# A graph layer on one core: eight of 692 gathers become plain row copies issued by the sync engine

**Trace summary.** One profiled execution on the slowest core, in us unless ns is written; L12 is line 12 of the kernel. 1 busy time (PEld: TensorE's weight loads), 2 busy tenths in 40 slices (PEclk: granted clock), 3 DMA queues, 4 the chain that ended last, 5 costly groups with the idle time before them and its releaser, 6 DMA issues.

```text
span 941.2 us, 30681 instructions
## 1 busy us (share of the span) xinstructions
PE 845.5 (90%) x12714; PEld 721.3 (77%) x12714; DVE 780.1 (83%) x1149; ACT 344.1 (37%) x421; POOL 688.5 (73%) x712
## 2 busy tenths in 40 slices
PE   5589999999999989989999989989899899999964
PEld 4478888888877878777777778777777787877744
DVE  7788888888888888888888888888888888888845
ACT  4533333333333333333333333333333333333323
POOL 4677777777777777777777777777777777777752
PEclk9889999999999999999999999999999999999987
DMA  5422222222222222222222222222222222222212
GB/s 163 111 68 65 67 66 66 66 67 66 68 70 65 69 67 66 68 66 70 68 68 68 68 67 67 68 67 68 69 65 71 66 69 67 65 69 66 64 41 69
DMA packets 66043, 65.93 MB, mean 70 GB/s; under 512 B 29735, under 2 KB 54300, under 8 KB 65870
## 3 DMA queue, kind: packets, MB, share of 16 engines
q0 software_dynamic: 22144, 45.40, 18.7%
q1 hardware_dynamic: 43172, 17.86, 6.9%
q10 hardware_dynamic: 554, 0.20, 0.1%
HBM read 60.13 MB, written 3.27 MB: 67 GB/s over the span
## 4 chain that ended last, share of the span: by engine, by line
POOL 70%; issue 23%; DVE 2%; PE 2%; DMA 1%; ACT 1%; ACTq 0%; SPq 0%; DVEq 0%; POOLq 0%
POOL ring L301 70%; DVE norm L402 1%; DMA proj<-p_sb 0%; DVE stats L408 0%; DMA ring<-proj,src_sb 0%; DMA x_sb<-x 0%; PE ps L817 0%; PE ps L714 0%; DVE norm L648 0%; ACT ps L392 0%; PE ps L740 0%; PE ps L663 0%; PE ps L806 0%; PE ps L678 0%; DVE u_sb L653 0%
## 5 line engine op out<-in xcount | busy, mean ns | idle before, releaser
L301 POOL DMA_INDIRECT ring<-proj,src_sb x692 | 669.6, 968 | 214.9 <-issue 210.6
L703 PEld LDWEIGHTS ps<-p_parts,hot_t 128*128 128x128 bf16 x8550 | 487.9, 98 | 23.5 <-issue 0.7
L703 PE MATMUL ps<-p_parts,hot_t 128*128 128x128 bf16 x8550 | 497.1, 220 | 0.0
L714 PE MATMUL ps<-ring,ident 128*128 128x512 f32 x460 | 182.2, 519 | 61.9 <-DMA ring<-proj,src_sb 61.7
L358 ACT ACTIVATE low_sb<-ps 128x896 f32<-128x896 f32 (+1 forms) x116 | 105.8, 912 | 296.4 <-PE ps L714 296.4
L468 DVE TENSOR_TENSOR hot_t<-ps,node_of 128x3200 bf16<-128x3200 int16 x113 | 206.1, 1824 | 3.9
L524 DVE TENSOR_TENSOR t_low<-ps,t_middle 128x896 bf16<-128x896 f32 x114 | 124.5, 1092 | 82.3 <-ACT t_middle L366 82.3
L714 PEld LDWEIGHTS ps<-ring,ident 128*128 128x128 f32 x460 | 78.9, 191 | 134.6 <-DMA ring<-proj,src_sb 70.0
L516 DVE TENSOR_TENSOR ps<-ps,low_sb 128x896 f32<-128x896 f32 x114 | 125.1, 1098 | 52.1 <-ACT low_sb L358 49.3
L364 ACT CAST t_high<-ps 128x896 bf16<-128x896 f32 x114 | 103.2, 905 | 138.2 <-DVE ps L516 131.1
L366 ACT CAST t_middle<-ps 128x896 bf16<-128x896 f32 x114 | 103.2, 905 | 133.0 <-DVE ps L520 133.0
(11 more groups left out here) (66 smaller groups left out, 329.6 us busy)
## 6 DMA issues: line engine op xcount, KB each, us to landing
ring<-proj,src_sb POOLq DMA_INDIRECT x692
e_raw<-edge_rows SPq DMA_DIRECT2D x116, 63.0 KB
src_all<-src_narrow SPq DMA_DIRECT2D x114, 32.0 KB
proj<-p_sb SPq DMA_DIRECT2D x5, 320.0 KB, 4.3
out<-norm SPq DMA_DIRECT2D x6, 256.0 KB
x_sb<-x SPq DMA_DIRECT2D x4, 320.0 KB, 4.6
w_raw<-w1b_rows SPq DMA_DIRECT2D x1, 441.0 KB
src_sb<-src_cols SPq DMA_DIRECT2D x1, 406.0 KB, 7.6
```

The lines of the kernel that those rows point to most:

```text
L301: nc.gpsimd.indirect_dma_start(ring[:, s, t, :], None, proj, bass.IndirectOffsetOnAxis(ap=src_sb[:, g * TPG + t:g * TPG + t + 1], axis=0)) ...
L703: last = nc.tensor.matmul(z_ps[s][:, t * F:(t + 1) * F], hot_t[:, k % HOTS, c, :], p_parts[:, c, part, :], start=False, stop=False)
L714: last = nc.tensor.matmul(z_ps[s][:, lo:hi], ident[:, :], rows[:, lo:hi], start=False, stop=True)
```

**Starting point.**

| what | before |
|---|---|
| time, median of 3 | 942.21 us |
| profiled execution: its own time / its span | 942.97 / 941.2 us |
| granted TensorE clock, mean share of full speed | 0.982 |
| busy: TensorE / its weight loads | 845.5 / 721.3 us |
| busy: VectorE / GpSimd / ScalarE | 780.1 / 688.5 / 344.1 us |
| chain that ended last | GpSimd L301 70%, issue 23%, VectorE 2%, TensorE 2% |
| DMA: packets / MB / mean | 66,043 / 65.93 / 70 GB/s |

**Task.**

```python
# x: 3125 nodes x 128, 103125 edges sorted by dst, 3 attributes an edge
h   = relu(layernorm(x))
m   = concat([h[src], edge_attr], axis=1)         # one row of h for every edge
t   = leaky_relu(m @ W1.T, 0.01)
s   = segment_sum(t, dst, 3125)
h_N = s / max(degree, 1)
out = x + relu(concat([h, h_N], axis=1) @ W2.T + b2)
```

**Patch.** Of the six gathered tiles of groups 15, 28, 41, 54, 67, 80, 93 and 106, the last is not gathered by GpSimd. Its 128 rows are copied by the sync engine, one DMA of 512 bytes for each, the row's number being loaded from SBUF into a register, two numbers a load. Ten rows are issued after the edge attributes of each group, from group 2 on. The rows land in a tile of their own, and TensorE adds that tile with a matmul of its own.

```diff
+ROWS_A_GROUP = 10
+ROW_GROUPS = tuple(range(15, LATE - 1, 13))
+ROW_LOADS = 2
...
-GATHERED = [tiles_of(g) - picked_tiles(g) for g in range(GROUPS)]
+GATHERED = [tiles_of(g) - picked_tiles(g) - (g in ROW_GROUPS) for g in range(GROUPS)]
...
+        row_ids = sb("row_ids", [1, len(ROW_GROUPS) * P], i32)
+        row_tile = sb("row_tile", [P, 2, F])
...
+        row_ids_in = sem("row_ids_in")
+        rows_in = [sem(f"rows_in{n}") for n in range(len(ROW_GROUPS))]
...
+            sp.dma_start(row_ids[:, :], src_rows).then_inc(row_ids_in, 16)
...
+            def load_rows(first):
+                for i in range(first, min(first + ROWS_A_GROUP, len(ROW_GROUPS) * P), ROW_LOADS):
+                    n = i // P
+                    if i % P == 0 and n >= 2:
+                        sp.wait_ge(z_ready, ROW_GROUPS[n - 2] + 1)
+                    _, ids = nc.values_load_multi_w_load_instructions(row_ids[0:1, i:i + ROW_LOADS], engines=[sp.engine],
+                                                                      min_val=0, max_val=NODES - 1,
+                                                                      skip_runtime_bounds_check_because="sources are nodes, as for the gathers")
+                    for j, row in enumerate(ids):
+                        p = (i + j) % P
+                        sp.dma_start(row_tile[p:p + 1, n % 2, :], proj[ds(row, 1), :]).then_inc(rows_in[n], 16)
+
+            sp.wait_ge(row_ids_in, 16)
+            sp.wait_ge(proj_out, 16 * CHUNKS)
             for g in range(2, GROUPS):
                 load_edges(g, g % 2)
                 if AHEAD <= g + 1 < LATE:
                     load_sources(g + 1)
+                load_rows((g - 2) * ROWS_A_GROUP)
...
-                        last = nc.tensor.matmul(z_ps[s][:, lo:hi], ident[:, :], rows[:, lo:hi], start=False, stop=True)
+                        stop = lo == 0 or g not in ROW_GROUPS
+                        last = nc.tensor.matmul(z_ps[s][:, lo:hi], ident[:, :], rows[:, lo:hi], start=False, stop=stop)
+                if g in ROW_GROUPS:
+                    n, t = ROW_GROUPS.index(g), GATHERED[g]
+                    pe.wait_ge(rows_in[n], 16 * P)
+                    last = nc.tensor.matmul(z_ps[s][:, t * F:(t + 1) * F], ident[:, :], row_tile[:, n % 2, :], start=False, stop=True)
                 last.then_inc(z_ready, 1)
```

More of the change, by code:

```diff
@@ L25 @@
 LATE, LAST = GROUPS - 2, GROUPS - 1
+ROWS_A_GROUP = 10
+ROW_GROUPS = tuple(range(15, LATE - 1, 13))
+ROW_LOADS = 2
+assert P % ROW_LOADS == 0 and ROWS_A_GROUP % ROW_LOADS == 0 and ROWS_A_GROUP * 13 >= P
 TWICE = ()
@@ L67, with build @@
 ID_BASE = 8192
-def build(nc, x, src_cols, src_last, dst_cols, dst_rows, edge_rows, split_signs, w1a, w1b_rows, w2a, w2b, b2, proj, src_narrow, out):
+def build(nc, x, src_cols, src_rows, src_last, dst_cols, dst_rows, edge_rows, split_signs, w1a, w1b_rows, w2a, w2b, b2, proj, src_narrow, out):
     import concourse.bass as bass
@@ L835 @@
     for g in range(LATE):
-        src_last[FIRST_PICK[g]:FIRST_PICK[g + 1]] = src_pad.reshape(GROUPS, TPG, P)[g, GATHERED[g]:]
+        src_last[FIRST_PICK[g]:FIRST_PICK[g + 1]] = src_pad.reshape(GROUPS, TPG, P)[g, TPG - picked_tiles(g):]
     dst_pad = np.full(GROUPS * GROUP, NODES, dst.dtype)
@@ L854 @@
         "src_cols": np.ascontiguousarray(src_pad.reshape(-1, P).T),
+        "src_rows": np.concatenate([src_pad.reshape(-1, P)[g * TPG + GATHERED[g]] for g in ROW_GROUPS]).reshape(1, -1),
         "src_last": src_last.reshape(PICK_ROWS, 2 * P),
```

**Effect.** Run time went up by 15.2%.

The changed kernel takes 1082.84 us (median of 4, 1079.45 to 1091.59), against 941.78 us for the kernel before in the same comparison: a ratio of 1.1519, with a 95% interval of 1.1475 to 1.1562. It is 141 us slower. The profiled execution took 1081.77 us, its span is 1080.0 us and its mean granted TensorE clock 0.946, against 0.982 before.

The account below looks back on a forecast made before the run. The prediction took GpSimd's gathers to pace the loop between 30 and 910 us. Eight gathers fewer gave 942.2 - 10.2 = 932.0 us; it predicted 932.3, a few tenths added for imperfect catching up, range 929.5 to 948.

Parts of the forecast that it names:

- What bounds the loop before: Loop from 30 to 910 us: GpSimd sets the pace, 1.272 us a gather, 7.63 us a group of six.
- The price of a copy: Sync engine, ten more one-row copies a group: up to 0.4 us each, 4 us in all.
- The way to the other side: Sync engine: pair loads and arithmetic over 0.65 us, step 8.1 us, edge attributes late, about 982 us; chance of slower 0.27.
- that leaves about 2.8 us of the 7.63 for register loads and address arithmetic, whose price no row shows: Sync engine, each group: 4 us of copies and 0.8 of its own leave about 2.8 of 7.63 us.
- the likeliest case: Whole kernel: eight gathers fewer shorten GpSimd's chain, giving 932.3 us; chance of faster by over 0.2% 0.66.
- the rival: Over 102 groups everything runs at the sync engine's 8.1 us step: about 982 us; chance of slower 0.27.
- The gain of 8 x 1.272 = 10.2 us: GpSimd's chain in the loop: eight of 692 gathers removed at 1.272 us each save 10.2 us.
- about 6.96 us is its own work: TensorE, one group: 7.31 us between row additions, less 0.35 waiting for gathered rows, leaves about 6.96 us.

**Why the prediction was wrong.**

Main cause: with ten row copies and five register loads a group, the sync engine needs 8.86 us of its own instruction time for a group, where GpSimd, which set the pace over most of the loop, needs 7.63 us. With stray stretches its mean step is 9.07 us: it issued the edge attributes of group 2 at 30.15 us and those of group 104, 102 steps later, at 955.30. The attributes are fetched between the rows by the same engine, so VectorE waited 117 us for them, TensorE for VectorE, and GpSimd 152 us for ring slots. 102 x (9.07 - 7.63) = 147 us, less a few us of lead that the engine starts with and of catching up after group 104, comes near the 141 us measured. It is shown from four sides, against 942.60 us for the kernel before: with fixed row numbers in place of the loads the kernel took 939.08 us, with eight rows a group in place of ten (and six tiles in place of eight) 939.08 us, with one load for ten registers in place of five for two 938.68 us; with the sync engine's work kept whole and all tiles gathered again it took 1087.02 us (one run).

Right in the prediction:

- What bounds the loop before from about 250 us on: GpSimd, at about 1.27 us a gather and 7.6 us a group. Steps of the sync engine under that pace (7.22 us with eight rows) cost nothing, and steps over it did.
- The price of a copy, up to 0.4 us: its median was 0.26 us in the changed kernel, and with fixed numbers ten copies took 2.95 us. Their traffic was free: beside all 692 gathers, 1,024 of them measured a ratio of 1.0004.
- The way to the other side, late edge attributes at the sync engine's pace, was named and is the one that came.

Wrong in it:

- The step that failed is "that leaves about 2.8 us of the 7.63 for register loads and address arithmetic, whose price no row shows", from which the likeliest case assumed that it would be enough. Five loads alone take 5 x 0.73 = 3.65 us, and with ten times 0.037 + 0.029 us (0.66 us) of address arithmetic, the ten copies and the gaps, 5 x 1.61 = 8.05 us go to the rows, besides 0.8 for the engine's own two copies. The rows chosen for the prediction showed no price, but the trace of the kernel before has one: TensorE's sequencer loads one number a group from SBUF into a register, in 0.30 us, with 0.146 us of arithmetic (minimum, median and maximum in ns):

```profile
L757 PEldq TENSOR_LOAD <-meta x116: 295/300/489, 49.5 to 913.7; - x116
L757 PEldq FUSED_REGOPS  x116: 146/146/160, 50.1 to 914.1; - x116
```

  By an estimate from this row, ten numbers at 0.30 us are 3.0 us, over the 2.8 that were left, before any arithmetic. The Trainium skill, page "DMA: Bandwidth & Descriptors", section "Latency and other measured facts", puts the floor of a `tensor_load` at about 600 ns. By that rule five loads would be 3.0 us by an estimate, over the 2.8 that were left too. The trace agrees for the loads of two numbers: the shortest took 0.637 us, the median 0.729. It doesn't for others: the loads of one number just shown took 0.30 us, and one of four numbers on the sync engine 0.492, and here the measurement decides.
- The size of the rival: a step of 8.1 us and 982 us in all. The mean step was 9.07 us, so the excess over the pace was 1.44 us a group and not 0.45. An engine that has 0.5 us too little in a group loses 50 us over a hundred groups, so an unknown price beside a narrow margin called for a far wider range, up to 1,080 us and more, and for a chance of slower above 0.27.
- The gain of 8 x 1.272 = 10.2 us was mis-sized as well. With the eight gathers left out and nothing fetched in their place the kernel took 938.24 us against 941.59, only 3.35 us less. By the starts of its first gathers in each group, GpSimd did win 1.1 to 1.4 us at each of the eight places, 10.0 us in all, but was only 4.45 us ahead at group 113. The term took it that a lead once won is kept. About 2 us of it went in small steps between those places, in which gathers ran longer, and 3.5 us in two long stretches, told of below.
- "Between 30 and 910 us GpSimd sets the pace" doesn't hold up to about 250 us. In the kernel before, TensorE was busy for all of the 190 us from 60 to 250 us and waited there for no gathered row (the stretch, its length, then busy time of TensorE, its weight loads, VectorE, ScalarE and GpSimd with the number of instructions, the granted clock, the DMA share and GB/s):

```profile
60.00:250.00 190.00, 190.00 (x2812) 162.05 (x2811) 160.04 (x223) 71.72 (x98) 144.89 (x149) 1.00 0.25 67
```

  The chain that ended last runs through GpSimd there all the same: it is followed back from later gathers, and none of them shows a wait. In groups 2 to 26 TensorE also has the nodes' own part, 0.82 us from its first product to the add, and a group takes it 7.71 us, more than the 7.63 of six gathers, so "about 6.96 us is its own work" is too little there. Gathers that are missing in this stretch can't make it faster at once: with the eight gathers left out and nothing fetched in their place, TensorE added the rows of group 4 0.52 us later than in the kernel before, and those of group 28 still 0.52 us later. Only after that did it draw ahead, by 0.89 us at group 32. Some lines of the chain of waits of that kernel, which runs through TensorE alone from about 75 to 253 us (start, duration, what):

```profile
166.42 0.40 PE ps L737 x2
166.83 0.41 PE ps L738 x2
167.24 1.49 PE ps L727 x4
...
174.13 0.40 PE ps L737 x2
```

  L737 and L738 are the own part, L727 adds the gathered rows; 174.13 - 166.42 = 7.71 us. The rows read for the prediction came from 300 us on, after this stretch.
- In the later part, GpSimd lost about 1.8 us each at its 327th and 653rd gather after the first, in the three kernels with 684 gathers that kept the common pace: with fixed row numbers, with one load for ten registers, and with nothing fetched. With fixed row numbers there was a third such stretch, of 1.74 us at the 113th gather after the first, which took its lead over the kernel before from 3.4 to 1.9 us; with eight rows a group and 686 gathers there was one, of 2.15 us at the 221st. In none of the three kernels with 692 gathers did GpSimd stand for more than 0.3 us at a gather without a waited-for engine or DMA. No waiter or releaser shows at the long stretches, so their cause stays open. That the two of them come with the shorter list of gathers and not with the copies is shown, as far as one trace of each kernel shows it, by the kernel without copies that has them and by the kernel with all copies and all gathers that doesn't; why at these gathers isn't.

**What to carry to other kernels.**

A queue that only issues small transfers has a budget like any engine: add up its instructions for one round of the loop, register loads first, and compare the sum with the pace of the loop. Below that pace they cost nothing, above it each round loses the difference, and whatever else stands in that queue in program order is late with them. Where the price of an instruction is unknown, look for it on every engine of the trace before: here it stood there, at another sequencer. Load more registers with one instruction (here ten numbers took 1.70 us in the mean, in place of 3.65) where row numbers must come from memory, and before counting a removed instruction as time gained, measure what it is worth with nothing put in its place.

**What the runs showed of the hardware.**

- A load from SBUF into registers took the sync engine 0.73 us for two numbers, in the median of 512 loads, and for ten numbers by turns about 1.13 and 2.26 us; one of four numbers took 0.49. On TensorE's and VectorE's sequencers one number took 0.30 us. Nothing else of the sync engine's sequencer ran meanwhile.
- One-row copies of 512 bytes cost the sequencer about 0.30 us each with the gap when the address is fixed (ten in 2.95 us), and somewhat over 0.4 us when it comes from a register (ten in 3.99 and in 4.32 us, in the kernel with one load). With fixed addresses and all tiles gathered, 1,024 of them had no measurable effect on the kernel's time: 942.23 against 941.59 us, ratio 1.0004.
- A standstill of GpSimd reached TensorE as a wait and then as slower work. In the kernel with nothing fetched, GpSimd stood 2.07 us from 451.3 us on. TensorE then waited 3.10 us for rows, and its next four-matmul piece took 2.45 us in place of 1.56:

```profile
462.17 2.45 PE L727 MATMUL ps<-ring,ident 128*128 128x512 f32 x4 [3.10 <-DMA ring<-proj,src_sb]
```

  In the same kernel the granted clock was 1.00 from 458 to 462 us, while TensorE was busy for only 1.07 of 4.00 us, and 0.59 in the mean over the next 4 us, so most of these were at the lower of its two levels, 1.2 GHz:

```profile
458.00:462.00 4.00, 1.07 (x20) 0.89 (x16) 3.25 (x5) 0.91 (x1) 2.88 (x4) 1.00 0.28 74
462.00:466.00 4.00, 3.83 (x33) 2.71 (x34) 0.64 (x2) 0.92 (x1) 2.98 (x4) 0.59 0.20 53
```

  The columns are those of the stretch from 60 to 250 us above.
